# Alignment from both corners in 128 lanes, and early keys whose weights come in pieces between row stores

## The chip, the cores and the metric

The kernel is one program on one core of a Trainium2 chip. The core has five engines with instruction streams of their own: TensorE (PE in the rows, PEld for its weight loads), VectorE (DVE), ScalarE (ACT), GpSimd (POOL) and SyncE (SP, which here issues transfers). They meet through semaphores only. The metric is the device time of one execution in microseconds, and the time asked for is the median of several.

## What is computed

Four layers run on x of 16 x 128 x 256, each a gated cross attention to a context `ctx_1024` of the same shape and a gated feed-forward. Two places matter. Layer 1's feed-forward sends each row to one of eight experts, and while it sorts the rows, keys and values of layer 2's attention are computed ahead for three batches, since they need the context alone. Layer 3's "attention" is dynamic time warping, cut here to its core:

```python
D = _pairwise_euclidean(small, large)          # small: context, large: normalised rows, 128 x 128 per batch
R = _dtw_cost(D)                               # R[i,j] = D[i,j] + min(R[i-1,j], R[i,j-1], R[i-1,j-1])
i_idx, j_idx, valid = _backtrack(R, T1, T2)    # from (127,127); among equals diagonal, then up, then left
expanded = zeros.at[j_idx].add(small[i_idx])   # each row's sum of the context rows that the path pairs with it
```

Layer 3's feed-forward uses ternary weights: each matrix divided by its mean magnitude and rounded to -1, 0 or 1.

## The kernel before

**Alignment** (`warped_alignment`, L2663 to L3104; the second argument `weights` prepares the ternary weights). Four stretches follow one another.

Head: for each of the 16 batches PE transposes the context (L2909) and the normalised rows (L2901) against the identity, POOL and DVE form -2 times the context and its squares, ACT takes the squares of the rows (L2855), and PE accumulates in PSUM one product with a constant matrix (L2917) and two dot products (L2920). DVE adds the rows' norm and clips at zero (`squared`), ACT takes the root (L2863), SP stores the batch's distances to DRAM. PE's order is written out by hand, two batches ahead.

Read-back: four transfers (`read_back`, L2730), two on SP's queue and two on ACT's, bring the distances back in another shape: a lane is one batch and one quarter of 32 columns, 4 x 16 = 64 lanes. The first step waits for the first of them, and steps 9, 17 and 25 for one more each.

Steps: `cost_step` treats one row of the table in two DVE instructions, a minimum (L3003) and a scan along the 32 columns (L3010). Quarter q runs 8 steps behind quarter q - 1, so there are 128 + 24 = 152 steps. After every second step SP sends the right edge of three quarters to the left edge of the next (L2789), and blocks of 16 rows are moved by POOL's queue to a table `costs` in which a partition is one batch and one of NB = 8 blocks. At step 5 R, R being 128 / NB = 16, DVE stops for `weights.scales`, two small instructions (L2375 and the next). The ternary weights follow it: POOL and ACT round, PE transposes twelve groups, ACT copies each out (L2350) and counts `T_out`. PE waits for `T_out` at 12 before it does anything of the trace back.

Trace back: DVE compares the three neighbours (L3041 on), carries a map from each block's last row to its first through 16 rows, walks the blocks with seven chained lookups (L3065), then finds the codes of each row in sixteen more (L3077). PE turns small results between partitions on the way (L2961). ACT and PE then build, batch by batch, the 0-1 matrix by two Signs and multiply it with the context.

**Routing** (`routed_experts`, L3247 to L4038, used for layers 1 and 2; `gated` is layer 2). Per row tile of 128 rows POOL or DVE normalises (L277), SP stores the row, PE transposes it, ACT copies that (L3450), PE makes the logits (L3437), DVE copies them (L3488). The stores and the early weights share SP's queue, whose first lines in layer 1 are

```python
early.load(sp)
for b in range(B):
    sp.wait_ge(s["xn"], b + 1)
    sp.dma_start(dram_rows(x_dram, b), xn[b % 4][:, :])
```

with `early.load` asking for two row tiles, 1 MB of key weights in two transfers, a bias and 1 MB of value weights. `xn` has four buffers. The work ahead is a `KeySite` (L847): fifteen pieces in a fixed order, for each batch a transposition T, keys K0 and K1, values V0 and V1. `fill` is PE's part (L898 for keys, L902 for values), `empty` ACT's copy out of PSUM (L924 for values), `send` the store to DRAM. Pieces 0 to 4 are made beside the logits of tiles 3, 6, 9 and 12 (`beside_logits`), the rest beside the sorting of the rows. The keys have one buffer, hT[0], and the values one, hT[1]. The same space is the experts' own, so ACT and DVE wait (`keys_sent`, `values_sent`) before the first tile (L3822).

## Time and profile before

| | us |
|---|---|
| median of 3 runs | 1556.9 |
| lowest, highest | 1552.32, 1558.84 |
| profiled execution | 1551.98 |
| its span in the trace | 1550.2 |
| PE, PEld, DVE, ACT, POOL busy | 1349.5, 1134.4, 873.2, 769.4, 387.6 |

The trace is of one execution, the profiled one; it lies close to the lowest of the three runs, and 1.8 us of it lie outside the span. Busy time is a sum over stages with different limits. TensorE's clock is shown as the granted share of full speed: near 1.00 is 2.4 GHz, 0.50 is 1.2 GHz. Times within the trace count from the start of the span.

### The profile page before, as it was taken

What the parts mean: (1) busy time and instruction counts of PE and PEld (TensorE: products, weight loads), DVE (VectorE), ACT (ScalarE), POOL (GpSimd) and SP (SyncE); (2) the same over time, 40 slices, a digit from 0 to 9 for tenths busy, and PEclk for the clock granted to TensorE, in tenths of its full rate; (3) what the DMA queues carried; (4) which work ended last, traced back from release to release, by engine and by line L of the source; (5) the groups of instructions that cost most, each with busy time, mean ns of one, the idle gap of its engine ahead of it and who ended that gap; (6) DMA issues with size and microseconds to landing.
All of it is one profiled execution on the core that took longest, in us unless ns stands there. A gap on an engine that the chain in (4) does not pass through costs nothing. (4 is left out here: it accounts for less than half of the span.)

```text
span 1550.2 us, 31871 instructions
## 1 busy us (share of the span) xinstructions
PE 1349.5 (87%) x10589; PEld 1134.4 (73%) x10598; DVE 873.2 (56%) x2230; ACT 769.4 (50%) x1908; POOL 387.6 (25%) x544
## 2 busy tenths in 40 slices
PE   8999878889799999988999989999999998210588
PEld 5888646677689998767888869699999996210355
DVE  6988755656412222207777755623232274688887
ACT  5666474520354443537777753355555433340277
POOL 1000000012032221001222121356666544320141
PEclk9999999999899999999999997799999998655799
DMA  7200000772421117554434422022222354321001
GB/s 222 70 20 15 2 28 19 255 264 42 160 80 38 36 32 229 193 193 138 133 130 135 147 49 82 17 76 93 93 93 94 78 197 163 54 19 8 1 14 41
DMA packets 119253, 145.40 MB, mean 94 GB/s; under 512 B 39248, under 2 KB 96352, under 8 KB 119008
## 3 DMA queue, kind: packets, MB, share of 16 engines
q1 hardware_dynamic: 98048, 94.78, 19.4%
q0 software_dynamic: 10848, 27.88, 6.4%
q10 hardware_dynamic: 10240, 21.24, 3.9%
q8 instruction: 67, 1.10, 0.3%
q14 instruction: 50, 0.41, 0.1%
HBM read 105.22 MB, written 37.49 MB: 92 GB/s over the span
## 5 line engine op out<-in xcount | busy, mean ns | idle before, releaser
L3822 PEld LDWEIGHTS L2f_bank<-L2f_xT,L2f_w_tile 128*128 128x128 f32 x1264 | 154.1, 192 | 7.5 <-ACT L2f_xT L3895 3.5
L3822 PE MATMUL L2f_bank<-L2f_xT,L2f_w_tile 128*128 128x128 f32 x1264 | 154.8, 276 | 3.0 <-ACT L2f_xT L3895 3.0
L3959 DVE TENSOR_TENSOR L2f_hT<-L2f_gate_h,L2f_bank 128x256 f32<-128x256 f32 x79 | 33.3, 421 | 148.9 <-ACT L2f_gate_h L3902 148.9
L1188 ACT ACTIVATE L2x_probs<-L2x_shifted,L2x_top 128x128 f32<-128x128 f32 x256 | 99.0, 388 | 20.9 <-DVE L2x_top L1263 20.9
L1055 POOL TENSOR_TENSOR L2x_probs<-L2x_probs,L2x_inv_sum 128x512 f32<-128x512 f32 x32 | 33.3, 1039 | 264.1 <-DVE L2x_inv_sum L1272 264.1
L3745 POOL DMA_INDIRECT L2f_y_rows<-L2f_xn,L2f_put_row x79 | 78.0, 987 | 55.7 <-DVE L2f_xn L3975 52.1
L3889 ACT COPY L2f_w_tile<-L2f_w_up 128x1024 f32 x79 | 82.7, 1046 | 18.2 <-issue 18.2
L3737 POOL DMA_INDIRECT L2f_rows<-L2f_x_rows,L2f_take_row x79 | 76.8, 972 | 44.9 <-DVE L2f_take_row L3706 21.2
L3822 PEld LDWEIGHTS L1f_bank<-L1f_xT,L1f_w_tile 128*128 128x128 f32 x736 | 85.7, 192 | 2.8 <-ACT L1f_hT L924 1.7
L3822 PE MATMUL L1f_bank<-L1f_xT,L1f_w_tile 128*128 128x128 f32 x736 | 86.0, 275 | 1.5 <-ACT L1f_hT L924 1.5
L3839 PE MATMUL L1f_bank<-L1f_w_down,L1f_hT 128*128 x368 | 83.1, 379 | 0.0
L3839 PE MATMUL L2f_bank<-L2f_w_down,L2f_hT 128*128 x316 | 81.4, 380 | 0.1
L3839 PEld LDWEIGHTS L1f_bank<-L1f_w_down,L1f_hT 128*128 128x128 f32 x368 | 68.2, 190 | 8.4
L3797 DVE TENSOR_SCALAR L1f_hT<-L1f_bank,expert_b 128x128 f32<-128x128 f32 x92 | 26.0, 345 | 81.3 <-PE L1f_bank L3822 81.2
L3795 ACT ACTIVATE L1f_hT<-L1f_bank,expert_b 128x128 f32<-128x128 f32 x92 | 26.3, 367 | 89.1 <-PE L1f_bank L3822 89.1
L3902 ACT ACTIVATE L2f_gate_h<-L2f_bank 128x256 f32<-128x256 f32 x79 | 30.2, 383 | 74.8 <-PE L2f_bank L3822 74.8
L3497 PEld LDWEIGHTS L2f_bank<-L2f_xT_all,sh_gu 128*128 128x128 f32 x512 | 62.4, 200 | 0.8
L3497 PE MATMUL L2f_bank<-L2f_xT_all,sh_gu 128*128 128x128 f32 x512 | 62.5, 283 | 0.0
L1094 PE MATMUL L2x_bank<-L2x_xT,L2x_wq 128*128 128x128 f32 x512 | 60.6, 277 | 0.0
L1094 PEld LDWEIGHTS L2x_bank<-L2x_xT,L2x_wq 128*128 128x128 f32 x512 | 59.4, 194 | 0.7 <-issue 0.7
L1140 PE MATMUL L2x_bank<-L2x_wo,L2x_headsT 128*128 128x256 f32 x256 | 58.0, 380 | 0.7 <-ACT L2x_headsT L1205 0.7
L3839 PEld LDWEIGHTS L2f_bank<-L2f_w_down,L2f_hT 128*128 128x128 f32 x316 | 53.9, 190 | 4.6 <-issue 0.5
(696 smaller groups left out, 3300.2 us busy)
## 6 DMA issues: line engine op xcount, KB each, us to landing
L1f_w_up<-in_L_ffn_w SPq DMA_DIRECT2D x16, 512.0 KB, 8.3
L1f_w_down<-in_L_ffn_w SPq DMA_DIRECT2D x16, 512.0 KB, 9.2
L2x_kT<-L2x_k_ahead SPq DMA_DIRECT2D x16, 512.0 KB, 4.6
L2x_v<-L2x_v_ahead SPq DMA_DIRECT2D x16, 512.0 KB, 3.3
L2f_got<-L2f_y_rows SPq DMA_DIRECT2D x16, 512.0 KB, 4.4
L2x_k_ahead<-L1f_w_tile ACTq DMA_DIRECT2D x11, 512.0 KB, 2.9
L2x_v_ahead<-L1f_w_tile ACTq DMA_DIRECT2D x11, 512.0 KB, 2.6
L2f_w_up<-in_L_ffn_gate_w SPq DMA_DIRECT2D x16, 256.0 KB, 3.7
```

The source lines that it names most:

```text
L1055: nc.gpsimd.tensor_tensor(probs[0][:, :, :], probs[0][:, :, :], inv_sum[:, 0, :][:, :, None].to_broadcast([P, 4, P]), ALU.mult).then_inc(s ...
L1094: last = nc.tensor.matmul(dst[:, i * P:(i + 1) * P], wq[:, k, t * P:(t + 1) * P], xT[j][:, k, :], start=(k == 0), stop=(k == KT - 1))
L1140: last = nc.tensor.matmul(back_bank[:, 0:D], headsT[j][:, i, :], wo[:, i, :], start=(i == 0), stop=(i == KTL - 1))
L1188: x = nc.scalar.activation(probs[c][:, i, :], shifted[c][:, i, :], ACT.Exp, scale=-1.0, bias=top[:, c, i:i + 1], accum_out=total[:, c, i:i ...
L3497: t = nc.tensor.matmul(bank[2 + 2 * j + u][:, f * P:(f + 1) * P], sh_gu[:, u, k, f * P:(f + 1) * P], xT_of(b)[:, k * P:(k + 1) * P], start ...
L3737: pool.indirect_dma_start(out=rows[t % 4][:, :], out_offset=None, in_=x_dram[:, :], in_offset=bass.IndirectOffsetOnAxis(ap=take_row[:, t:t ...
L3745: pool.indirect_dma_start(out=y_dram[:, :], out_offset=bass.IndirectOffsetOnAxis(ap=put_row[:, t:t + 1], axis=0), in_=y[t % 4][:, :], in_o ...
L3822: x = nc.tensor.matmul(products(j, m), w_tile[j][:, at:at + P], xT[j][:, k * P:(k + 1) * P], start=(k == 0), stop=(k == KT - 1))
L3839: x = nc.tensor.matmul(bank[6 + j][:, 0:D], hT[j][:, k * P:(k + 1) * P], cols(w_down, e * (FT * D) + k * D, D), start=(k == 0), stop=(k == ...
L3889: nc.scalar.copy(w_tile[j][:, 0:KT * UP], cols(w_up, e * (KT * UP), KT * UP)).then_inc(q["w_tile"], 1)
L3902: nc.scalar.activation(gate_h[j][:, 0:F], bank[2 + j][:, 0:F], ACT.Silu).then_inc(q["silu"], 1)
L3959: nc.vector.tensor_tensor(hT[j][:, 0:F], gate_h[j][:, 0:F], bank[2 + j][:, F:2 * F], ALU.mult).then_inc(q["h"], 1)
```

## The change

In the alignment a second walk is added from the corner (127,127) backwards, and both walks meet in the middle. The lanes are now batch, direction and quarter: 16 x 2 x 4 = 128. Each direction treats 64 rows, so a quarter needs 64 + 24 = 88 steps, and NB becomes 4, R stays 16. For the turned direction the distances are needed with rows and columns in reverse order, so the two transpositions become f32 matmuls against 0-1 matrices built on POOL: `both_ways` (identity and reversed identity, 256 columns) and `half_turned` (64 columns of the identity, 64 reversed). The norm of the rows is no longer summed by ACT but worked out from variance and deviation, and turned by one PE matmul. The second half of the distances is clipped on ACT (Relu with a bias), the first still on DVE, one after the other. Each read-back becomes two transfers.

After the last blocks PE turns the last row of one direction to the other (two matmuls, `met`), and some twenty DVE instructions find where the cheapest path crosses. The walk has three links. The codes come out in two directions, and one more PE turn (`ordered`) restores one order. The call of `weights.scales` stays at step 5 R.

In the routing, `KeySite` takes the order of its pieces, the buffer of each and a number of chunks as arguments. Layer 1's weights come as sixteen transfers of 128 KB, one behind each row store. DVE empties pieces 0 to 4 in place of ACT, and SP sends what `send` has for them between its stores. The pieces of the three batches are interleaved, with K of batches 1 and 2 and V of batch 2 in one buffer; the emptying of the rest moves in ACT's program, and piece 10 is filled behind the routing matmuls in place of before them. The bias b2 is loaded after the last row store, not the eighth. The other sites load their values in two halves.

```diff
+        for i, piece in self.order:
+            if piece in ("K0", "V0"):
+                j = self.held[i, piece[0]]
+                self.before[i, piece[0]], self.uses[j] = self.uses[j], self.uses[j] + 1
...
+    def load_weights(self, eng, of, chunk):
+        n = 512 // self.chunks
+        at = slice(n * chunk, n * chunk + n)
+        dst = (self.wk if of == "k" else self.wv)[:, :, at]
+        src = self.core.ins[L2_X["w" + of]].rearrange("d n h -> d (n h)").rearrange("(k p) e -> p k e", p=P)[:, :, at]
+        eng.dma_start(dst, src).then_inc(self.s[f"w_{of}{chunk // self.chunks}"], 16)
...
         if i == 0 and not self.loaded:
-            pe.wait_ge(s["w_k" + kind[1] if kind[0] == "K" else "w_v"], 16)
+            pe.wait_ge(s[f"w_{kind.lower()}"], 16 * self.chunks)
...
+        half, j = int(kind[1]), self.held[i, kind[0]]
+        after(dve, s[f"sent{j}"], 16 * self.before[i, kind[0]])
...
+            dve.wait_ge(s["w_b"], 16)
+            x = nc.vector.tensor_tensor(dst.rearrange("p (t c) -> p t c", c=P), bank[:, :].rearrange("p (t c) -> p t c", c=P),
+                                        self.bk[:, 4 * half:4 * half + 4, None].to_broadcast([P, 4, P]), ALU.add)
+        else:
+            x = nc.vector.tensor_copy(dst, bank[:, :])
...
+        half, j = int(kind[1]), self.held[i, kind[0]]
+        after(act, s[f"sent{j}"], 16 * self.before[i, kind[0]])
...
+    def sent(self, eng, j):
+        after(eng, self.s[f"sent{j}"], 16 * self.uses[j])
...
+    H = P // 2
+    HB = 2 * B
+    NB = 4
+    R = H // NB
...
-    STEPS = P + (NQ - 1) * LEAD
+    STEPS = H + (NQ - 1) * LEAD
...
+            for h in range(2):
+                at = q * HB + h * B
+                eng.dma_start(dist3[at:at + B, 1:CW, first:first + H],
+                              dist_dram[:, q * C:(q + 1) * C, h * H:(h + 1) * H]).then_inc(s[f"placed{q}"], 16)
...
+            nc.gpsimd.memset(both_ways[:, :, :], 0.0).then_inc(s["turned"], 1)
+            nc.gpsimd.memset(half_turned[:, :], 0.0).then_inc(s["turned"], 1)
+            pool.wait_ge(s["turned"], 2)
+            nc.gpsimd.affine_select(out=both_ways[:, 0, :], in_=both_ways[:, 0, :], compare_op=ALU.not_equal, fill=1.0,
+                                    base=0, pattern=[[-1, P]], channel_multiplier=1).then_inc(s["turned"], 1)
+            nc.gpsimd.affine_select(out=both_ways[:, 1, :], in_=both_ways[:, 1, :], compare_op=ALU.not_equal, fill=1.0,
+                                    base=1 - P, pattern=[[1, P]], channel_multiplier=1).then_inc(s["turned"], 1)
...
+            def back_half(b):
+                act.wait_ge(s["dots"], b + 1)
+                act.wait_ge(s["x_norm_back"], 2)
+                after(act, s["dist"], b - 1)
+                nc.scalar.activation(sq_dist[b % 2][:, H:P], bank[4 + b % 2][:, H:P], ACT.Relu,
+                                     bias=x_norm[:, 1, b:b + 1]).then_inc(s["sq_back"], 1)
...
-                nc.scalar.copy(xT[b % 2][:, :], bank[b % 2][:, 0:D]).then_inc(s["xT_out"], 1)
+                nc.scalar.copy(xT[b % 2].rearrange("p k h c -> p (k h c)"), bank[b % 2][:, :]).then_inc(s["xT_out"], 1)
...
+                back_half(b)
+                act.wait_ge(s["sq_back"], b + 1)
...
-                    t = nc.tensor.transpose(bank[b % 2][:, k * P:(k + 1) * P], xn[b % 3][:, k * P:(k + 1) * P],
-                                            core.ident[:, :])
+                    t = nc.tensor.matmul(bank[b % 2][:, k * D:(k + 1) * D], xn[b % 3][:, k * P:(k + 1) * P],
+                                         both_ways[:, :, :].rearrange("p h c -> p (h c)"), start=True, stop=True)
...
-                    t = nc.tensor.transpose(bank[2 + b % 2][:, k * P:(k + 1) * P], ctx_all[:, b, k * P:(k + 1) * P],
-                                            core.ident[:, :])
+                    t = nc.tensor.matmul(bank[2 + b % 2][:, k * P:(k + 1) * P], ctx_all[:, b, k * P:(k + 1) * P],
+                                         half_turned[:, :], start=True, stop=True)
...
                 after(pe, s["sq_dist"], b - 1)
+                after(pe, s["sq_back"], b - 1)
                 nc.tensor.matmul(dst, quarter[:, :], ctx_sum[b % 3][:, :], start=True, stop=False)
                 pe.wait_ge(s["xT_out"], b + 1)
-                for k in range(KT):
-                    t = nc.tensor.matmul(dst, xT[b % 2][:, k * P:(k + 1) * P], ctx_neg2[b % 3][:, k * P:(k + 1) * P],
-                                         start=False, stop=(k == KT - 1))
+                for h in range(2):
+                    for k in range(KT):
+                        t = nc.tensor.matmul(dst[:, h * H:(h + 1) * H], xT[b % 2][:, k, h, :],
+                                             ctx_neg2[b % 3][:, k * P + h * H:k * P + (h + 1) * H],
+                                             start=False, stop=(h == 1 and k == KT - 1))
                 t.then_inc(s["dots"], 1)
 
-            stay_warm(core, bank[7], 3)
+            stay_warm(core, bank[7], 2)
+            pe.wait_ge(s["turned"], 6)
...
+            pe.wait_ge(s["sq_back"], B)
             weights.on_tensor(pe, bank)
 
 
             pe.wait_ge(weights.sems["T_out"], 12)
+            pe.wait_ge(s["swap"], 2)
+            pe.wait_ge(c["blocks"], 16 * (NB * NQ + 1))
...
+            pe.wait_ge(c["met"], 2)
+            nc.tensor.matmul(bank[6][0:HB, P:2 * P], last_row[:, :], both_ways[:, 1, :], start=True, stop=True
+                             ).then_inc(c["met"], 1)
...
                              start=True, stop=True)
             nc.tensor.matmul(bank[7][:, 2 * B:3 * B], place_out[:, :, :].rearrange("p k r -> p (k r)"), of_batch[:, :],
                              start=True, stop=True).then_inc(c["placed"], 1)
...
 
             def squared(b):
                 dve.wait_ge(s["dots"], b + 1)
-                dve.wait_ge(s["x_norm"], b + 1)
+                dve.wait_ge(s["sq_back"], b + 1)
...
+            nc.vector.tensor_scalar(temps[:, 1, :], temps[:, 1, :], -LN_EPS, float(D), ALU.add, ALU.mult
+                                    ).then_inc(s["norm_step"], 1)
+            dve.wait_ge(s["norm_step"], 8)
+            nc.vector.tensor_tensor(temps[:, 1, :], temps[:, 1, :], core.rstd[:, :], ALU.mult).then_inc(s["norm_step"], 1)
+            dve.wait_ge(s["norm_step"], 9)
+            nc.vector.tensor_tensor(x_norm[:, 0, :], temps[:, 1, :], core.rstd[:, :], ALU.mult).then_inc(s["x_norm"], 1)
...
             for step in range(1, STEPS + 1):
                 if step % LEAD == 1 and step // LEAD < NQ:
-                    dve.wait_ge(s[f"placed{step // LEAD}"], 16)
+                    dve.wait_ge(s[f"placed{step // LEAD}"], 32)
                 if step == 5 * R:
                     weights.scales(dve, bank)
...
+            dve.wait_ge(c["met"], 1)
+            nc.vector.tensor_copy(last_row[:, :], bank[6][:, 0:HB]).then_inc(c["met"], 1)
             dve.wait_ge(c["iota"], 10)
...
+
+            dve.wait_ge(c["met"], 3)
+            link(nc.vector.tensor_copy(other[:, 0:P], bank[6][0:HB, P:2 * P]))
+            for d in range(2):
+                last = nc.vector.tensor_tensor(step_cost[:, d, :], costs3[0:HB, R, 1:W], other[:, d:d + P], ALU.add)
+            link(last)
+            best, chosen, diagonal = meeting[:, 0:1], meeting[:, 1:2], meeting[:, 2:3]
+            link(nc.vector.tensor_reduce(best, step_cost[:, :, :], AX.XY, ALU.min))
+            link(nc.vector.scalar_tensor_tensor(step_cost[:, :, :], step_cost[:, :, :], best, preferred[:, :, :],
+                                                ALU.is_equal, ALU.mult))
+            link(nc.vector.tensor_reduce(chosen, step_cost[:, :, :], AX.XY, ALU.max))
+            link(nc.vector.tensor_scalar(diagonal, chosen, 1.0, None, ALU.is_gt))
+            link(nc.vector.tensor_tensor(chosen, chosen, diagonal, ALU.subtract))
+            link(nc.vector.tensor_scalar(entry16[:, group[NB - 1]:group[NB - 1] + 1], chosen, forward[:, 1:2], forward[:, 3:4],
+                                         ALU.mult, ALU.add))
...
             for k in range(NB - 1, 0, -1):
                 here, above = group[k], group[k - 1]
-                link(nc.vector.scalar_tensor_tensor(low[:, :], ruler[0:B, 0:P], entry16[:, here:here + 1],
...
+                link(nc.vector.scalar_tensor_tensor(low[:, :], ruler[0:HB, 0:P], entry16[:, here:here + 1],
+                                                    bank[5][0:HB, k * P:(k + 1) * P],
                                                     ALU.is_equal, ALU.mult, accum_out=entry16[:, above:above + 1]))
...
+            nc.vector.tensor_copy(placed[:, :], bank[7][:, B:3 * B]).then_inc(c["placed_out"], 1)
+            dve.wait_ge(c["ordered"], 1)
+            nc.vector.tensor_scalar(bounds[:, 0, :], bank[7][:, 4 * B:5 * B], first_half[:, 3:4], 0.5 * UNIT,
+                                    ALU.subtract, ALU.add)
...
+                            chunks=4,
+                            order=[(0, "T"), (0, "K0"), (0, "K1"), (1, "T"), (0, "V0"), (0, "V1"), (2, "T"), (1, "K0"),
+                                   (1, "K1"), (2, "K0"), (2, "K1"), (1, "V0"), (1, "V1"), (2, "V0"), (2, "V1")],
+                            held={(0, "K"): 0, (0, "V"): 1, (1, "K"): 0, (2, "K"): 0, (1, "V"): 1, (2, "V"): 0})
+            beside_logits = {3: (0,), 6: (1,), 10: (2,), 13: (3, 4)}
...
-                early.load(sp)
+                early.load_rows(sp, 0)
+                early.load_bias(sp)
...
-                if not gated and b == 7:
+                if not gated:
+                    early.load_weights(sp, "kv"[b // 8], b % 8)
+                    if b == 3:
+                        early.load_rows(sp, 1)
+                    for n in beside_logits.get(b - 2, ()):
+                        early.send(sp, n)
+                if not gated and b == B - 1:
...
-                if not gated:
-                    empty_early(act, beside_logits.get(b, ()))
...
+                    for n in beside_logits.get(b - 1, ()):
+                        early.empty_by_vector(dve, n, early_bank(n))
...
-                fill_early(pe, range(6, 11))
+                fill_early(pe, range(6, 10))
...
-                empty_early(act, range(5, 9))
+                act.wait_ge(early.s["out"], 5)
+                empty_early(act, range(5, 8))
...
-                if not gated:
-                    empty_early(act, (9 + n,))
+
+            if not gated:
+                empty_early(act, (8, 9))
...
-                fill_early(pe, range(11, 15))
+                fill_early(pe, range(10, 15))
...
-                empty_early(act, (11, 12))
+                empty_early(act, (10,))
...
-                empty_early(act, (13, 14))
+                empty_early(act, (11, 12, 13, 14))
...
-                early.keys_sent(act)
+                early.sent(act, 0)
```

## Rows read from the trace of the kernel before

**Rows 1.** Timeline, alignment: start us, us, engine line op, out<-in, [idle before <-releaser]
```profile
1303.11 0.59 PE L2909 MATMUL turn<-ident,L3x_ctx 128*128 128x128 f32 x2
...
1326.38 0.71 PE L2920 MATMUL L3x_bank<-L3x_scratch 128*128 128x128 f32 x4 [0.20 <-ACT L3x_scratch L2863]
...
1329.50 0.86 SPq L2730 DMA_DIRECT2D dist_wave<-dist_dram  x2
...
1334.97 0.18 DVE L3003 TENSOR_TENSOR low_wave<-cost_wave 64x32 f32<-64x32 f32 x1 [6.96 <-DMA dist_wave<-dist_dram]
```

**Rows 2.** Timeline, PE alone, one batch of the distances
```profile
1314.62 0.38 PE L2909 MATMUL turn<-ident,L3x_ctx 128*128 128x128 f32 x2
...
1315.28 0.61 PE L2920 MATMUL L3x_bank<-L3x_scratch 128*128 128x128 f32 x4
...
1315.73 0.38 PE L2909 MATMUL turn<-ident,L3x_ctx 128*128 128x128 f32 x2
```

**Rows 3.** Per-line views: xcount, ns min/median/max; last, L2789's landing
```profile
L3003 DVE TENSOR_TENSOR low_wave<-cost_wave x152: 155/184/187, 1335.0 to 1409.0; 64x32 f32<-64x32 f32 x152
...
L2789 SPq DMA_DIRECT2D low_wave<-cost_wave x72: 582/582/737, 1335.9 to 1405.7; - x72
...
DMA to landing us min/median/max: 1.7/1.8/3.2
```

**Rows 4.** Timeline, DVE, trace back
```profile
1412.03 2.29 DVE L3041 TENSOR_TENSOR L3x_scratch<-costs 128x2048 bf16<-128x2048 f32 x1 [2.53 <-DMA costs<-cost_wave]
...
1440.56 0.33 DVE L3065 SCALAR_TENSOR_TENSOR low<-ruler,entry,L3x_bank 16x128 f32<-16x128 f32 x1
...
1444.22 0.16 DVE L3074 TENSOR_SCALAR code<-L3x_bank 128x1 f32<-128x1 f32 x1 [0.73 <-PE L3x_bank L2961]
...
1444.41 0.48 DVE L3077 SCALAR_TENSOR_TENSOR found<-ruler,code,L3x_scratch 128x256 f32<-128x256 f32 x1
```

**Rows 5.** Windows: stretch, us; PE PEld DVE ACT POOL busy; PEclk, DMA, GB/s
```profile
1335.00:1409.50 74.50, 6.20 (x50) 5.38 (x50) 62.88 (x306) 20.17 (x21) 17.76 (x31) 0.50 0.26 19
```

**Rows 6.** Timeline, ternary weights, DVE and ACT
```profile
1373.62 0.15 DVE L2375 TENSOR_SCALAR w_mean<-L3x_bank 128x3 f32<-128x3 f32 x1
...
1392.44 2.05 ACT L2350 COPY w_down<-turn 128x512 bf16<-128x512 bf16 x4 [0.70 <-PE turn L2367]
```

**Rows 7.** Timeline, routing of layer 1
```profile
393.15 0.41 DVE L277 TENSOR_SCALAR L1f_xn<-x,rstd,neg_mean_rstd 128x256 f32<-128x256 f32 x1 [7.09 <-DMA L1f_x_rows<-L1f_xn]
...
398.76 3.76 PE L898 MATMUL L1f_bank<-key_front_turned,L1f_w_tile 128*128 128x128 f32 x16
...
405.10 2.03 PE L898 MATMUL L1f_bank<-key_front_turned,L1f_w_tile 128*128 128x128 f32 x16
...
414.49 0.17 DVE L3488 COPY L1f_logits<-L1f_bank 128x8 f32<-128x8 f32 x1 [0.28 <-PE L1f_bank L3437]
...
435.73 3.65 PEld L3822 LDWEIGHTS L1f_bank<-L1f_xT,L1f_w_tile 128*128 128x128 f32 x32 [1.69 <-ACT L1f_hT L924]
```

**Rows 8.** Windows, routing of layer 1 and of layer 2
```profile
386.50:393.10 6.60, 0.10 (x1) 0.01 (x1) 0.00 (x0) 0.17 (x1) 1.67 (x2) 0.67 0.86 304
...
938.00:942.00 4.00, 4.00 (x23) 4.00 (x22) 2.01 (x6) 2.04 (x7) 0.00 (x0) 0.50 0.57 200
```

**Rows 9.** Timeline, eight loads, 256 columns moved, a 512-column copy
```profile
413.39 0.97 PEld L3437 LDWEIGHTS L1f_bank<-L1f_router,L1f_xT 128*128 128x128 f32 x8 [0.35 <-ACT L1f_xT L3450]
...
1254.66 1.89 PE L3508 MATMUL L2f_bank<-sh_down,L2f_hT 128*128 128x256 f32 x8
...
412.48 0.58 ACT L924 COPY L1f_hT<-L1f_bank 128x512 f32<-128x512 f32 x1 [1.35 <-PE L1f_bank L902]
```

**Rows 10.** Per-line view of the read-backs L2730: landing
```profile
DMA to landing us min/median/max: 5.4/7.1/8.8
```

**Rows 11.** DMA issues: xcount, KB, median us to landing
```profile
L2x_k_ahead<-L1f_hT ACTq DMA_DIRECT2D x3, 512.0 KB, 3.0
```

**Rows 12.** Per-line groups of ACT: xcount, busy us, mean ns, idle before
```profile
L3586 ACT ACT_TABLE_LOAD x1 | 1.3, 1283 | 0.0
```

More of the change, by code:

```diff
@@ L847, with __init__ @@
 class KeySite:
-    def __init__(self, core, tag, keys, n, wk, wv, bk, rows, turned, k, v, loaded=False):
+    def __init__(self, core, tag, keys, n, wk, wv, bk, rows, turned, k, v, loaded=False, order=None, held=None, chunks=1):
         self.core, self.keys, self.n, self.first, self.loaded = core, keys, n, keys.take(n), loaded
@@ L857, in __init__ @@
             self.order += [(i, "K0"), (i, "K1")] + [(i + 1, "T")] * (i + 1 < n) + [(i, "V0"), (i, "V1")]
+        self.chunks = chunks
+        if order:
+            self.order = order
         self.number = {piece: at for at, piece in enumerate(self.order)}
-        self.nk, self.nv = len(k), len(v)
-        self.s = core.sems_in(tag, ["w_k0", "w_k1", "w_v", "w_b", "rows0", "rows1", "filled", "out", "k_sent0", "k_sent1",
-                                    "v_sent0", "v_sent1"])
+        self.held = held or {(i, kind): (kind == "V") * len(k) + i % len(k if kind == "K" else v)
+                             for i in range(n) for kind in "KV"}
+        self.buffers, self.uses, self.before = k + v, [0] * len(k + v), {}
+        for i, piece in self.order:
+            if piece in ("K0", "V0"):
+                j = self.held[i, piece[0]]
+                self.before[i, piece[0]], self.uses[j] = self.uses[j], self.uses[j] + 1
+        self.s = core.sems_in(tag, ["w_k0", "w_k1", "w_v0", "w_v1", "w_b", "rows0", "rows1", "filled", "out"] +
+                              [f"sent{j}" for j in range(len(self.buffers))])
     def load_rows(self, eng, i):
@@ L904, in fill, with empty_by_vector @@
         t.then_inc(s["filled"], 1)
+    def empty_by_vector(self, dve, n, bank):
+        i, kind = self.order[n]
+        nc, s = self.core.nc, self.s
+        dve.wait_ge(s["filled"], n + 1)
+        if kind == "T":
+            nc.vector.tensor_copy(self.turned[i % 2], bank[:, 0:D]).then_inc(s["out"], 1)
+            return
+        half, j = int(kind[1]), self.held[i, kind[0]]
+        after(dve, s[f"sent{j}"], 16 * self.before[i, kind[0]])
+        dst = self.buffers[j][:, half * 512:half * 512 + 512]
+        if kind[0] == "K":
+            dve.wait_ge(s["w_b"], 16)
[3 more added lines that the diff above has]
+            x = nc.vector.tensor_copy(dst, bank[:, :])
+        x.then_inc(s["out"], 1)
     def empty(self, act, n, bank):
@@ L2712, in warped_alignment @@
             "quarter", "cleared", "xn", "xT", "xT_out", "ctxT", "ctx_neg2", "ctx_sq", "ctx_sum", "x_norm", "dots",
-            "sq_dist", "dist", "low", "row"] + [f"placed{q}" for q in range(NQ)] + [f"hand{i}" for i in range(HANDS)])
+            "sq_dist", "sq_back", "dist", "low", "row", "turned", "x_norm_back", "swap"] + [f"placed{q}" for q in range(NQ)] + [f"hand{i}" for i in range(HANDS)])
         c = core.sems_in("L3c", ["blocks", "step", "iota", "leave", "gathered", "enter", "entry", "ways", "turn", "unit",
-                                 "codes", "placed", "bounds", "signs", "mark", "out", "updated"])
+                                 "met", "codes", "placed", "placed_out", "ordered", "bounds", "signs", "mark", "out", "updated"])
         load_of = [i for i, n in enumerate(LOADS) for _ in range(n)]
@@ L2969, in _ @@
                              start=True, stop=True).then_inc(c["placed"], 1)
+            pe.wait_ge(c["placed_out"], 1)
+            nc.tensor.matmul(bank[7][:, 4 * B:6 * B], half_turned[:, :], placed[:, :], start=True, stop=True
+                             ).then_inc(c["ordered"], 1)
             for b in range(B):
@@ new lines, in _ @@
+            link(last)
+            link(nc.vector.tensor_scalar(preferred[:, 1, :], preferred[:, 1, :], 1.0, None, ALU.add))
+            dve.wait_ge(c["met"], 3)
+            link(nc.vector.tensor_copy(other[:, 0:P], bank[6][0:HB, P:2 * P]))
+            for d in range(2):
+                last = nc.vector.tensor_tensor(step_cost[:, d, :], costs3[0:HB, R, 1:W], other[:, d:d + P], ALU.add)
+            link(last)
+            best, chosen, diagonal = meeting[:, 0:1], meeting[:, 1:2], meeting[:, 2:3]
```

173 lines of the change are left out of this document (96 added, 77 removed).

## The prediction

> **What bounds the kernel now.** The page shows a chain of stages that follow one another with barriers between them, so a change is worth what it moves inside its own stage; only two stages are touched: the routing of layer 1 (start to about 436 us) and the alignment of layer 3 (1298 to 1470 us). I read the timeline of both, then the windows over their long stretches for TensorE's clock, then the per-line views of the recurrence and of the transfers beside it.
>
> In the alignment stage the reader sees four stretches in a row. First the distances: PE starts batch 0 at 1303.11 and ends batch 15 at 1326.38 + 0.71 = 1327.1 [rows 1]; in the steady part a batch takes 1315.73 - 1314.62 = 1.11 us and PE has no gap in it [rows 2]. Then the read-back: issued at 1329.50, first step at 1334.97 [rows 1]. Then 152 steps of two DVE instructions [rows 3]; the last block lands and the trace back begins at 1412.03 [rows 4], so a step costs about (1409.5 - 1335.0) / 152 = 0.49 us, while PE runs at the lower level (0.50, 1.2 GHz) and is nearly idle [rows 5]. Last the trace back, all on DVE with short turns to PE [rows 4].
>
> Beside the steps ACT and PE make the ternary weights. They start only when DVE calls the scales, at step 80, 1373.62, and end at 1392.44 + 2.05 = 1394.49 [rows 6]. Today that is 17.5 us before it is needed.
>
> In the routing stage the row normalisation stands still for 7.09 us, because the row stores lie behind 2 MB of early weights on SP's queue [rows 7]. PE cools in that hole: in 386.5 to 393.1 it does 0.10 us of work, the transfers are 86% busy and the mean clock is 0.67 [rows 8]; the first early-key piece then takes 3.76 us, the same piece warm 2.03 [rows 7]. The last logits leave at 414.49, the first expert tile starts at 435.73 [rows 7].
>
> **Alignment, the head (a cost).** Transposes that were one pass become real f32 matmuls against an identity that also turns the order. At the pace of the four 128-column instructions of a dot product, (1315.73 - 1315.28) / 4 = 0.11 us each [rows 2]: the context costs 4 x 0.11 = 0.44 (was 0.22), the rows with 256 moving columns 4 x 0.22 = 0.88 (was 0.22; eight such instructions take 1.89 [rows 9], 0.24 each), the quarter matmul stays 0.22. The dots become eight instructions of 64 columns in place of four of 128. No row has 64 columns. The bounds are half the 128-column pace, 8 x 0.055 = 0.44, and the pace of weight loads with hardly any columns behind them, 0.97 for eight [rows 9]. Each of the eight loads 128 x 128 weights, as in that row, so I take 0.9. A batch is then 0.44 + 0.88 + 0.22 + 0.9 = 2.4 us of PE (1.95 to 2.5) against 1.11. ACT per batch: a copy of 512 columns, 0.58 [rows 9], a rectified half and a root, both shorter, with a turn to DVE between them: under 2 us, so PE bounds, and the two square instructions that ACT loses are worth nothing.
>
> The Trainium skill ("TensorE: Matmul & The Clock Gate", Back-to-back issue gap) lists about 60 cycles for an isolated matmul of up to 64 columns, some 25 ns at the upper level. By it the eight would cost an estimated 0.2 us, a batch 1.7, and the head about 10 us less than below; the row of eight loads speaks against that with 0.12 each [rows 9], and nothing below rests on it.
>
> Sixteen batches are 38.4 us. PE starts an estimated 1.5 us earlier (one of three warm-up matmuls of 512 columns in two passes is dropped, 8 x 0.11 = 0.9 warm, 1.8 at half the clock [rows 2]; the first work of the changed kernel is still at the lower level, which by 3.76 against 2.03 [rows 7] nearly doubles it, +1). End: 1301.6 + 38.4 + 1 + about 0.5 for the mirrored norm and the short first waits = 1341.5, against 1327.1: **+14.5** (8.5 to 17). The six POOL instructions that build the identities run where POOL waits for rstd anyway; uncovered they would cost about a microsecond, since the first transposition waits for them. After the last dots a half on ACT, then a half on DVE, then the root stand in series where DVE and root stood: +0.4.
>
> Read-back: each of four transfers becomes two, with pieces of 256 B in place of 512 B. The first lands 5.4 us after its issue, the last two 7 to 9 [rows 10]. If bytes count, one more issue of 0.43 us is all (0.86 for two [rows 1]); if pieces count, the 3.3 us between the first and the last landing, which is half of the bytes, is paid once more by the first half. I take **+1.3** (0.4 to 3.5). The Trainium skill ("DMA: Bandwidth & Descriptors", Specifications) wants 512 B for full rate and has smaller pieces read and written back; by that alone the sum would go to the 3.5. No row here has pieces of 256 B.
>
> First step: +16.2 (9.3 to 21).
>
> **Alignment, the steps (the gain, and where it stops).** 64 of 152 steps go; 128 lanes cost no more than 64, since an instruction's time is set by the 32 or 33 elements of a lane. 64 x 0.49 = 31.4 us would be saved. But R is 128/8 = 16 before and 64/4 = 16 after, so the scales are still called at step 80, now of 88. From the first step: scales at 1373.62 - 1334.97 = 38.65, weights done 20.87 later at 59.5; the steps end at 43.5 and their blocks land at about 46. The new wait: PE takes the join's first matmul only after the last weight transpose has been copied out (T_out at 12). Behind it on PE stand the join, the trace back's matmuls and all else; DVE waits for `met`. So DVE stands for some 13.5 us, and the steps' gain is cut from 31.4 to 77.06 - 59.5 = 17.5 [rows 1, 4, 6].
>
> Then the join, which is new and in series: two small matmuls at the lower level and about twenty DVE instructions. A PE turn costs 0.73 (1444.22) [rows 4]; while the second one runs DVE does ten tiny ones, 0.16 each and shorter when not chained. Then a copy and two sums of 128 columns, 0.33 each or less, three of 256, 0.48 each, three tiny with chain, 0.2 each [rows 4]: 0.8 + 1.9 + 0.9 + 1.4 + 0.6 = **5.5** (4.5 to 7). Net of the steps: **-12.0**.
>
> The trace back is unchanged in size (16 rows of 128); the walk has 3 links, not 7: 4 x 0.38 = -1.5 (0.33, and the short read of its sum) [rows 4]; the order is restored by a copy, one PE turn and one more DVE instruction: +1.1. Net -0.4.
>
> Alignment in sum: 16.2 - 12.0 - 0.4 = **+3.8** (-3.5 to +9).
>
> **Routing (the gain).** Weights go in sixteen pieces of 128 KB behind the row stores, so the 7.09 us hole closes and with it most of the cold work (1.7 on the first key piece [rows 7]); SP then issues a store and a piece per row tile. DVE takes over five emptyings from ACT, between logits, where it idles. Logits end 9 us earlier (5 to 11): a loop without the hole can cool too, as layer 2's does, PE full and 0.50 in 938 to 942 [rows 8].
>
> New waits. SP, after store 12, waits for K1's emptying before it sends the keys; stores and pieces 13 to 15 are queued behind, and V1's fill waits for these; I give it nothing, since PE has three more logits and V0 to do (up to 1.5 if that cover is gone). ACT: K of batches 1 and 2 now share one buffer, so (2, K0) waits for the send of (1, K), 3.0 us [rows 11]; behind it stand the next pieces, the first expert weights and the transposed rows, and PE's first tile waits for all fifteen pieces. And one piece more (about 2.0 us as the warm one) lies behind the routing matmuls, where PE used to be full before them. Together +2 on the 21.2 us between last logits and first tile [rows 7]. Routing in sum: **-7** (-3 to -9.5). Layer 1's tiles carry that through to the end; the later loads of values in two halves change nothing, as PE was not waiting for them.
>
> **Sum.** -7 + 3.8 = -3.2. The profiled execution took 1552.0 (span 1550.2 and 1.8 around it), so 1548.8; the median of the runs shown, 1556.9, is 4.9 above it, and a timed median is asked for: 1553.7, say **1553**.
>
> **Rivals.** (a) *Narrow matmuls are cheap.* Dots cost 0.44: 14 steady batches x 0.45 = 6 us less, 1547. For it: the moving part is halved. Against: the eight loads [rows 9]. (b) *Slower: SP's hand-off becomes the pace of the steps.* It sends 96 lanes in place of 48 every two steps. Now an issue takes 0.58 of the 0.98 us that two steps take, and it lands in 1.8 [rows 3]; it decides once an issue passes 0.98. If it doubles with its elements to 1.16, 40 pairs to step 80 cost 0.18 each, 7.3 us: 1560. Against: issue times of the other transfers do not follow their size (0.43 for 256 KB [rows 1]). (c) *The routing loop stays cold.* Logits only 4 earlier, net -2: 1558. (d) *Relu and root live in different tables.* 32 loads of 1.28 us [rows 12] make ACT the bound at about 4 us a batch: +20, 1573. Against: layer 1 rectifies on ACT after a load for Exp with no further load.
>
> **How the numbers follow.** Forecast 0.60, (a) 0.13, (b) 0.10, (c) 0.13, (d) 0.04. About 0.5%, 7.8 us, is what a measurement of this kernel can tell from no change. Below 1549: two thirds of (a) (0.09) and a quarter of the forecast, with the routing or the head at its best (0.15): 0.24. Above 1564.7: (d), and half of (b), with the read-back at its upper end: 0.09. The rest 0.67. The range leaves out (d) and the far ends of the others: 1542 to 1563.
>
> **What would show it.** Right: a batch of distances at about 2.4 us with PE full; the first step some 16 us later after the stage's start; scales at step 80 and then DVE idle for over 10 us until the first `met` copy, released by PE after the last copy to w_down; no DVE wait for row stores in the routing, the first key piece near 2 us. Wrong: a batch under 2 us; DVE waits at every few steps for low_wave; table loads between Relu and root; last logits less than 5 us earlier after the stage's start, or the first tile more than 24 us behind them.

## The result, and the profile after

The changed kernel takes 1560.25 us (median of 20 runs, 1552.79 to 1568.18), the kernel before 1554.76 (20 runs, 1549.57 to 1558.84): a ratio of 1.0035, 95% interval 1.0023 to 1.0047, that is 5.4 us slower. The forecast was 1553 in a range of 1542 to 1563, worked out from a gain of 3.2 us. The time lies in the range; the sign is the other one.

The profiled execution of after has a span of 1557.0 us. Its alignment in the timeline (start us, us, engine, line, operation, [idle before <- releaser]); the rows answer to [rows 1, 2, 4, 6]. The line of eight products of 64 columns is the dot products of a batch; L3016 is the join's first matmul:

```profile
1318.60 1.00 PE L2985 MATMUL L3x_bank<-L3x_scratch 128*128 128x64 f32 x8
...
1319.44 0.66 PE L2972 MATMUL turn<-half_turned,L3x_ctx 128*128 128x128 f32 x4
...
1319.94 1.03 PE L2964 MATMUL turn<-both_ways,L3x_scratch 128*128 128x256 f32 x4
...
1320.80 0.38 PE L2981 MATMUL L3x_bank<-L3x_scratch,quarter 128*128 128x128 f32 x2
...
1321.02 1.00 PE L2985 MATMUL L3x_bank<-L3x_scratch 128*128 128x64 f32 x8
...
1341.11 1.00 PE L2985 MATMUL L3x_bank<-L3x_scratch 128*128 128x64 f32 x8
...
1351.54 0.19 DVE L3086 TENSOR_TENSOR low_wave<-cost_wave 128x32 f32<-128x32 f32 x1 [7.71 <-DMA dist_wave<-dist_dram]
...
1392.70 0.15 DVE L2408 TENSOR_SCALAR w_mean<-L3x_bank 128x3 f32<-128x3 f32 x1
...
1397.17 0.24 DVE L3093 TENSOR_TENSOR_SCAN cost_wave<-low_wave,dist_wave 128x33 f32<-128x33 f32 x1
...
1411.54 2.06 ACT L2383 COPY w_down<-turn 128x512 bf16<-128x512 bf16 x4 [0.70 <-PE turn L2400]
...
1413.65 0.63 PE L3016 MATMUL L3x_bank<-swap,costs 32*128 32x32 f32 x2 [0.86 <-ACT w_down L2383]
...
1414.38 0.19 DVE L3134 COPY last_row<-L3x_bank 128x32 f32<-128x32 f32 x1 [16.97 <-PE L3x_bank L3016]
...
1418.95 2.29 DVE L3166 TENSOR_TENSOR L3x_scratch<-costs 128x2048 bf16<-128x2048 f32 x1
```

Read it from the top. From one batch's dot products to the next it is 1321.02 - 1318.60 = 2.42 us with PE full, where it was 1.11. The last dot product ends at 1342.1, the first step starts at 1351.54, the last of 88 steps ends at 1397.4. Then DVE stands for 16.97 us. What releases it is PE's first matmul of the join, and PE in turn was released by the last copy of the ternary weights (0.86 <- ACT w_down), which ends 20.90 us after the scales at 1392.70. The trace back starts at 1418.95, 6.9 us later than in [rows 4].

The routing of layer 1, timeline again, rows that answer to [rows 7]; L917 is a piece of the early keys, L921 one of the early values (V1), L3965 the first expert tile:

```profile
390.41 3.76 PE L917 MATMUL L1f_bank<-key_front_turned,L1f_w_tile 128*128 128x128 f32 x16
...
404.42 1.24 PE L3578 MATMUL L1f_bank<-L1f_router,L1f_xT 128*128 128x8 f32 x8
404.73 0.43 SPq L895 DMA_DIRECT2D L1f_w_tile<-in_L_xattn_Wv  x1
...
408.72 3.31 PE L921 MATMUL L1f_bank<-L1f_w_tile,key_front_turned 128*128 128x512 f32 x4 [3.06 <-issue]
...
412.90 0.29 DVE L3777 COPY L1f_work<-L1f_bank 128x128 f32<-128x128 f32 x1 [3.65 <-PE L1f_bank L3688]
...
432.98 5.44 PE L3965 MATMUL L1f_bank<-L1f_xT,L1f_w_tile 128*128 128x128 f32 x32 [2.35 <-ACT L1f_hT L960]
```

The windows over V1 (columns as in [rows 5]), and the issues of the value pieces (KB, median us to landing):

```profile
408.70:412.90 4.20, 4.18 (x11) 2.37 (x12) 0.52 (x2) 0.59 (x1) 0.00 (x0) 0.59 0.31 117
```
```profile
L1f_w_tile<-in_L_xattn_Wv SPq DMA_DIRECT2D x8, 128.0 KB, 3.3
```

The 7.09 us hole is gone and the last logits leave PE at 405.66. But the last value piece is only issued at 404.73, behind the last row store, and such a piece lands 3.3 us later in the median. PE stands 3.06 us before V1; "issue" says that the profile names no releaser, and `v_pairs` below tests the piece. PE does V1 in 3.31 us at a mean granted clock of 0.59, where it takes 1.88 to 1.96 at the upper level, and the counting of the rows is queued behind V1 on PE, so DVE's sorting waits 3.65 us. The first expert tile starts at 432.98. Both stages in numbers, each counted from its first warm-up matmul (379.04 here, 381.75 before; 1297.78 and 1297.86):

| us | before | after |
|---|---|---|
| routing: end of the last logits | 32.70 | 26.62 |
| routing: start of the first expert tile | 54.01 | 53.94 |
| routing: first matmul of layer 2 | 311.32 | 313.40 |
| alignment: first step | 37.11 | 53.76 |
| alignment: first step to trace back | 77.06 | 67.41 |
| alignment: trace back to the first matmul of the feed-forward | 63.76 | 63.62 |

In this pair of traces the routing gives nothing at the first tile and is 2.1 us behind at layer 2, and the alignment loses 6.9. The spans differ by only 6.8 because after was 2.7 us ahead when the routing began, most of it from the end of layer 0's attention, which the change does not touch: the same four matmuls take 2.08 us there in the trace of before (at 178.47) and 1.13 in that of after (at 178.96).

### The profile page after: what moved, and what is told of

Same layout as the page of the kernel before. It is cut to its first block and busy times, and to the rows that moved or that the text cites. A ratio compares the mean times of both kernels' runs of the same rounds, so it can differ in the third digit from the quotient of the medians.

```text
span 1557.0 us, 31939 instructions
## 1 busy us (share of the span) xinstructions
PE 1369.4 (88%) x10728; PEld 1154.1 (74%) x10728; DVE 855.0 (55%) x2130; ACT 772.3 (50%) x1881; POOL 381.3 (24%) x534
## 3 DMA queue, kind: packets, MB, share of 16 engines
q8 instruction: 68, 1.11, 0.3%
## 5 line engine op out<-in xcount | busy, mean ns | idle before, releaser
L3965 PEld LDWEIGHTS L2f_bank<-L2f_xT,L2f_w_tile 128*128 128x128 f32 x1264 | 154.1, 192 | 7.5 <-ACT L2f_xT L4038 3.5
L3965 PE MATMUL L2f_bank<-L2f_xT,L2f_w_tile 128*128 128x128 f32 x1264 | 154.8, 276 | 3.1 <-ACT L2f_xT L4038 3.1
L3965 PEld LDWEIGHTS L1f_bank<-L1f_xT,L1f_w_tile 128*128 128x128 f32 x736 | 87.3, 195 | 3.7 <-ACT L1f_hT L960 2.6
L3965 PE MATMUL L1f_bank<-L1f_xT,L1f_w_tile 128*128 128x128 f32 x736 | 87.6, 278 | 2.4 <-ACT L1f_hT L960 2.4
L3880 POOL DMA_INDIRECT L2f_rows<-L2f_x_rows,L2f_take_row x79 | 76.9, 974 | 44.9 <-DVE L2f_take_row L3849 21.3
```

Source lines behind the costliest of these rows:

```text
L3880: pool.indirect_dma_start(out=rows[t % 4][:, :], out_offset=None, in_=x_dram[:, :], in_offset=bass.IndirectOffsetOnAxis(ap=take_row[:, t:t ...
L3965: x = nc.tensor.matmul(products(j, m), w_tile[j][:, at:at + P], xT[j][:, k * P:(k + 1) * P], start=(k == 0), stop=(k == KT - 1))
```

## The experiments

**One part alone.** Two kernels take half of the change each: `route_only` is the kernel before with `KeySite` and `routed_experts` of after, `align_only` the kernel before with `warped_alignment` of after.

> The kernel before with the change in the routing and the early keys alone. Theory C (the logits end 5.8 us earlier, but PE then waits for the last value piece, works cold, and is the bound up to the first expert tile): within 3 us of the kernel before, 1553 to 1557. Theory D (the gain of 7 is there): about 1548.

Measured 1553.17 us, ratio to before 0.9996 (0.9980 to 1.0012): -0.6 us, in an interval from -3.1 to +1.9. Theory C holds; a gain of 7 is out.

> The kernel before with the change in the alignment alone (routing and early keys as before). Theory C (the whole loss lies in the alignment, the routing gives about nothing): 6.8 us above the kernel before by the traces, about 1561.5. Theory D (the routing does win some 7 us, and the alignment loses that much more than its stage shows): about 1567.

Measured 1561.03, ratio 1.0040 (1.0022 to 1.0059): +6.2 us. Theory C holds again; the two halves add to +5.6, the whole is +5.4. In the trace of `align_only` the routing is that of before, and yet the last logits leave 35.40 us after the start of the stage, not 32.70. Its timeline and the windows over its second key piece (columns as in [rows 5]):

```profile
399.06 3.76 PE L898 MATMUL L1f_bank<-key_front_turned,L1f_w_tile 128*128 128x128 f32 x16
...
406.37 3.76 PE L898 MATMUL L1f_bank<-key_front_turned,L1f_w_tile 128*128 128x128 f32 x16
```
```profile
402.60:409.90 7.30, 7.30 (x36) 7.00 (x35) 1.49 (x6) 2.15 (x7) 0.00 (x0) 0.50 0.25 84
```

The second piece took 3.76 where [rows 7] has 2.03. Here the granted clock is 0.50 up to 409.90, 27.9 us after the start of the stage; in the trace that the forecast was made from it was 0.98 over 402.30 to 405.10, from 20.6 us after the start. Of four traces with the routing of before, three are of the later kind (`before_scales8`, `align_only`, `align_scales8`: logits at 35.41, 35.40, 34.89, tile at 56.69, 56.70, 56.18), and the one of [rows 7] is the fast exception. Against the mean of the four, 34.6, the logits of the changed routing (after, `route_only`, `scales8`, `turn_pass`: 26.62, 28.11, 26.62, 26.62) come 7.6 earlier. The way from there to the first tile is 21.3 in all four of before and 25.2 to 27.8 in these four, 5.4 more in the mean. The tile is 2.2 earlier, layer 2's first matmul 0.8, which agrees with the 0.6 of the timed runs.

The 1.4 us between these two are lost in two of the four traces, after and `scales8`. There the first tile itself is slow, 5.44 and 5.25 us for 32 products in place of 3.81, and from its start to layer 2 it is 259.5 and 259.2, against 256.9 to 257.8 in the six others.

**The place of the scales.** One line of the changed kernel, and the same in the kernel before:

```diff
-                if step == 5 * R:
+                if step == 8:
```

> The changed kernel with one edit: DVE calls the scales at step 8 of 88, not at step 80. Theory A (DVE's wait of 16.97 us before the join is for the last copy of the ternary weights): the weights are ready some 21 us after step 8, long before the steps end, the wait shrinks to the landing of the last block, about 3 us after the last step, and the run is 13 us shorter than the changed kernel, about 1547, 0.5% below the kernel before. Theory B (the wait is for the blocks or for the join's own matmuls, and the weights only happen to end at the same moment): no difference from the changed kernel, 1560.

Measured 1547.5, ratio to before 0.9956 (0.9937 to 0.9975): 12.3 us below the changed kernel, and below the kernel before. Its timeline around the join:

```profile
1356.53 0.15 DVE L2408 TENSOR_SCALAR w_mean<-L3x_bank 128x3 f32<-128x3 f32 x1
...
1402.33 0.60 PE L3016 MATMUL L3x_bank<-swap,costs 32*128 32x32 f32 x2 [25.72 <-DMA costs<-cost_wave]
...
1403.03 0.19 DVE L3134 COPY last_row<-L3x_bank 128x32 f32<-128x32 f32 x1 [3.52 <-PE L3x_bank L3016]
```

The same matmul is now released by the landing of the last block, and DVE's wait is 3.52 in place of 16.97. Theory A is shown, B is out.

> The kernel before with the scales at step 8 of 152. If the place of the call binds only where the steps are few (theory A), nothing changes, 1555, as the weights end 17.5 us before they are needed. If an early start of the weights helps or hurts for another reason (ACT's and PE's work beside the steps), the run moves by more than 3 us.

Measured 1553.63, ratio 0.9997 (0.9975 to 1.0020). With 152 steps the place of the call is free; it became a cost by the change, which left it at step 80.

> The change in the alignment alone with the scales at step 8, routing as before. Theory C (the routing part gives about nothing): 13 below 1561, about 1548, the same as the changed kernel with early scales. If the routing part does give 7: about 1554.

Measured 1548.38, ratio 0.9958 (0.9941 to 0.9976), the same as with the routing of after. Theory C holds a third time.

**The last value pieces.**

```diff
-                    early.load_weights(sp, "kv"[b // 8], b % 8)
+                    if b < 8:
+                        early.load_weights(sp, "k", b)
+                    elif b < 12:
+                        early.load_weights(sp, "v", 2 * (b - 8))
+                        early.load_weights(sp, "v", 2 * (b - 8) + 1)
```

> The changed kernel with the eight value pieces sent two at a time behind row stores 8 to 11, in place of one behind each of 8 to 15. Theory E (PE's wait of 3.06 us before V1, and the cold work behind it, come from the last value piece that is issued after the last row store): the wait goes, V1 runs warm, the first expert tile comes 4 to 5 us earlier after the stage's start, about 1555.5. Theory F (PE would have stood there for another reason, or the larger transfers delay the row stores as much): no difference from the changed kernel, 1560.

Measured 1558.1, ratio 1.0023 (1.0007 to 1.0039). Timeline:

```profile
407.63 1.24 PE L3582 MATMUL L1f_bank<-L1f_router,L1f_xT 128*128 128x8 f32 x8
408.72 1.96 PE L921 MATMUL L1f_bank<-L1f_w_tile,key_front_turned 128*128 128x512 f32 x4
...
432.24 3.81 PE L3969 MATMUL L1f_bank<-L1f_xT,L1f_w_tile 128*128 128x128 f32 x32 [0.47 <-issue]
```

The wait is gone, V1 runs at the upper level in 1.96, and so does the first tile (3.81 for 32 in place of 5.44). The tile comes 50.19 us after the stage's start, 3.8 earlier than in the trace of after. The mechanism E is shown. Its worth is less sure. By the ratios it is 1.9 us, and their intervals overlap. By four traces with the pairs (`v_pairs` and the three kernels below that have them) against the four above, the way from the last logits to the tile is 24.1 in place of 26.7, and layer 2's first matmul comes 3.6 earlier, as no first tile of these four is slow.

> The changed kernel with both edits, scales at step 8 and value pieces in pairs. If the two gains are of different stages and add: 12.75 and 2.15 below the changed kernel, about 1545.3. If the earlier routing is given back in the layers between: 1547.5, as with the scales alone.

Measured 1543.69, ratio 0.9935 (0.9908 to 0.9962), 3.3 us below the scales alone by the ratios. The intervals overlap here too, but the sign is the same.

**The head.** The reordering transpositions in the transpose mode of the kernel before:

```diff
-                    t = nc.tensor.matmul(bank[b % 2][:, k * D:(k + 1) * D], xn[b % 3][:, k * P:(k + 1) * P],
-                                         both_ways[:, :, :].rearrange("p h c -> p (h c)"), start=True, stop=True)
+                    for h in range(2):
+                        t = nc.tensor.transpose(bank[b % 2][:, k * D + h * P:k * D + (h + 1) * P],
+                                                xn[b % 3][:, k * P:(k + 1) * P], both_ways[:, h, :])
...
-                    t = nc.tensor.matmul(bank[2 + b % 2][:, k * P:(k + 1) * P], ctx_all[:, b, k * P:(k + 1) * P],
-                                         half_turned[:, :], start=True, stop=True)
+                    t = nc.tensor.transpose(bank[2 + b % 2][:, k * P:(k + 1) * P], ctx_all[:, b, k * P:(k + 1) * P],
+                                            half_turned[:, :])
```

> The changed kernel with the reordering transpositions in TensorE's transpose mode, as the kernel before has them, with the 0-1 matrices in the identity's place; the rows take two of 128 columns for each half. Theory G (real f32 matmuls make the head longer: a batch is bound by PE, 2.42 us): four transpositions for the rows and two for the context cost 0.66 in place of 1.32, a batch takes 1.8 to 2.0 us, the first step comes 7 to 10 us earlier, the run is 1550 to 1553. Theory H (the turn between ACT and DVE sets the batch, PE is only filled up): a batch stays near 2.4 and the run near 1560.

Measured 1554.4, ratio 1.0006 (0.9987 to 1.0024): 4.5 us below the changed kernel by the ratios, less than theory G's 7 to 10. A steady batch is even shorter than G says, but the head is not sixteen of them. Timeline and windows:

```profile
1302.04 2.01 ACTq L2344 DMA_DIRECT2D w_raw<-in_L_ffn_w_down  x1
1304.15 0.59 ACT L2925 COPY L3x_scratch<-turn 128x512 f32<-128x512 f32 x1 [3.84 <-issue]
...
1304.79 1.97 PE L2986 MATMUL L3x_bank<-L3x_scratch 128*128 128x64 f32 x8 [3.02 <-ACT L3x_scratch L2925]
...
1314.74 1.00 PE L2986 MATMUL L3x_bank<-L3x_scratch 128*128 128x64 f32 x8
...
1316.46 1.00 PE L2986 MATMUL L3x_bank<-L3x_scratch 128*128 128x64 f32 x8
```
```profile
1304.00:1310.00 6.00, 5.21 (x25) 5.21 (x26) 2.08 (x6) 2.80 (x7) 1.99 (x4) 0.51 1.01 353
```

A batch takes 1.72. Early in the head ACT stands 3.84 us while it issues the three loads of the raw weights, PE idles 3.02 us behind it, and the next 6 us run at 1.2 GHz (0.51). In the trace of after the same loads hold ACT for 2.54 us and PE for only 0.33: the longer batch covered them. From the first context transposition to the last dot product it is 35.4 us (40.8 in after), not 27.5.

The three edits together, `all_three`:

> The changed kernel with the three edits together: scales at step 8, value pieces in pairs, reordering transpositions in the transpose mode. If the three costs are of different stretches and do not hide one another: 12.75, 2.15 and 5.85 below the changed kernel's 1560.25, about 1539.5, 1% below the kernel before. If a shorter head only makes DVE wait for the sum of the weights' magnitudes at step 8, or meets ACT as the bound, less is left of the last: 1543.5, as without it.

Measured 1538.07, ratio 0.9905 (0.9883 to 0.9928), 20.2 us below the changed kernel by the ratios. The three edits alone come to 18.7 by the ratios, and 20.75 were expected from their medians. The costs lie in different stretches and add. On top of these three, `all_three_late` moves the loads of the raw weights:

```diff
-                if b == 0:
+                if b == 6:
                     weights.load(act)
```

> The three edits together, and ACT issues the three loads of the raw weights after the root of batch 6 in place of batch 0. With the shorter transpositions alone the head took 35.4 us from the first context transposition to the last dot product, though a steady batch took 1.72 us, 27.5 for sixteen. Theory I (the rest is ACT standing at its own issue of these loads while the queue is full of the context and the first stores, by which PE idles some 3 us and falls to 1.2 GHz for the next batches): the issue is quick later on, PE keeps its clock, the head shrinks by 4 to 7 us and the run is 1531 to 1534. Theory J (PE falls for want of work at the start of the stage whatever ACT does, or the stall only moves to batch 6): no difference from the three edits together, 1538.

Measured 1534.04, ratio 0.9875 (0.9852 to 0.9898): 4.7 us less by the ratios, whose intervals just overlap; it is the best of all, 1.25% below the kernel before. The reason is not quite that of theory I. First PE's row in `all_three`, then the rows of `all_three_late`:

```profile
1311.38 1.97 PE L2986 MATMUL L3x_bank<-L3x_scratch 128*128 128x64 f32 x8 [2.27 <-ACT L3x_scratch L2925]
```
```profile
1315.13 1.58 ACTq L2344 DMA_DIRECT2D w_raw<-in_L_ffn_w_down  x1
1316.80 0.58 ACT L2925 COPY L3x_scratch<-turn 128x512 f32<-128x512 f32 x1 [2.43 <-issue]
...
1317.44 1.10 PE L2986 MATMUL L3x_bank<-L3x_scratch 128*128 128x64 f32 x8 [1.59 <-ACT L3x_scratch L2925]
```

The third issue still takes 1.58 and ACT still stands 2.43 (3.09 in `all_three`), though the context landed 8 us before, so a queue full of the context is not what makes the issue slow: the stall moves to batch 6, as theory J says. But PE's idle time is 1.59 and not 2.27, the eight products behind it take 1.10 and not 1.97, the next 6 us run at a granted clock of 1.00 and not 0.50, and the head takes 31.0 us in place of 35.2. The idle time and the two batches behind it make 3.8 of these 4.2: 2.27 + 6.65 us in `all_three`, 1.59 + 3.56 in `all_three_late`. What sets the length of the issue, and why ACT and PE lose less at batch 6, stays open.

## Why the prediction was right or wrong

The alignment was right in its mechanism and 2.4 us short in size. The sign turned in the routing, and there mostly on one term: the wait of V1's fill for the last value pieces, to which the prediction gave nothing.

**What bounds the kernel** held: stages in a row, and a change worth what it moves in its own.

**The head** was right. PE per batch: dots 1319.44 - 1318.60 = 0.84 (0.9 was taken, bounds 0.44 and 0.97), context 0.50 (0.44), rows 0.86 (0.88), quarter 0.22; in sum 2.42 (2.4). The dots ended 15.1 us later in the stage (14.5). Eight instructions of 64 columns take 0.105 each, near the 0.12 of the eight loads in [rows 9]. The Trainium skill's 25 ns for an isolated matmul of so few columns ("TensorE: Matmul & The Clock Gate", Back-to-back issue gap) is not seen here, where each brings its own 128 x 128 weights. Rival (a) falls. `turn_pass` adds that PE did bound the batch.

**The read-back** was right: from the last dot product to the first step 9.43 in place of 7.88, +1.55 against +1.7 (1.3, and 0.4 for the halves in series). The first step came 16.65 later in its stage (16.2). Rival (d) falls: no table load stands between Relu and root.

**The steps** were short by 2.5 us. From the first step to the scales it took 41.16, not 38.65. The per-line views and the wait view (us in total, times, longest) of after:

```profile
L3086 DVE TENSOR_TENSOR low_wave<-cost_wave x88: 164/193/195, 1351.5 to 1396.9; 128x32 f32<-128x32 f32 x88
...
L2840 SPq DMA_DIRECT2D low_wave<-cost_wave x40: 589/590/1074, 1352.5 to 1393.4; - x40
...
DMA to landing us min/median/max: 1.8/1.8/4.8
```
```profile
DVE cost_wave L3093 <- DMA low_wave<-cost_wave: 1.6, 1, 1.6
```

One early hand-off landed after 4.8 us where the slowest of [rows 3] took 3.2, and DVE waited 1.6 for it; before it waited 0.5 once. That is 1.1 of the 2.5. The rest is the step itself: without these waits 0.500 in place of 0.483, as DVE's minimum takes 193 ns with 128 lanes, 184 with 64. "128 lanes cost no more" was almost right. Rival (b) falls: a hand-off issue still takes 0.59 and lands in 1.8. What the slow hand-off waited for was not tried; it comes in other traces of this alignment too (a wait of 1.7 to 1.9 in `align_only`, `v_pairs`, `turn_pass`, `scales8`), and the read-back's own transfers were still landing then, up to 10.6 us after their issue.

**The new wait** was right and is the main finding: the weights bind, 20.90 us after the scales (20.87). DVE stands 16.97; the 13.5 of the prediction counts from the landing of the blocks, and from the last step its own numbers give 16. The first step to the trace back takes 67.41 where 59.5 + 5.5 = 65.0 was forecast; the difference is the 2.5 above. The join took 5.35 (5.5, though the terms written down add to 5.6). The trace back gained 0.1, not 0.4. The alignment in sum: +6.9 in the traces, +6.2 timed, forecast +3.8.

**The routing** is where the sign was lost: -7 forecast, -0.6 measured. The step that failed is the wait of V1's fill for pieces 13 to 15. I saw it and gave it nothing, "since PE has three more logits and V0 to do"; SP issues the last piece 0.9 us before PE is done with these. The upper bound of 1.5 was too low as well: PE idles 3.06 and works on at a mean clock of 0.59 over the next 4.2 us. By the four traces each, the late piece costs 2.6 us on the way to the first tile and about 1 more behind it, where the first tile was slow in two of them; `v_pairs` takes the wait away. The sign of being wrong that the prediction had named for this is there: the first tile starts 27.3 us behind the last logits, more than 24. The other new waits, priced at 2, were 24.1 - 21.3 = 2.8. The 9 us on the logits were 7.6 by the four traces each, and 6.1 against the trace the forecast was made from: the hole was closed, but the first key piece, expected near 2 us, took 3.76 as before. Rival (c) named the end (routing near -2) by another way, logits that stay cold.

**The level.** The profiled execution of before had a fast routing, 54.01 where three others need 56.2 to 56.7. That part of the 4.9 us between it and the median was in the stage that I was pricing. The alignment's first step moves as much between traces of one code: it comes 34.2 to 37.9 us after the start of the stage in three traces with the alignment of before and 51.5 to 53.8 in six with the changed one; the means differ by 16.4. And the median that the forecast started from, 1556.9 of three runs, is 2.1 above that of twenty. This brought the forecast nearer to the measured time, by luck: the sum itself missed by 8.6 us, from -3.2 to +5.4.

**The chances.** Within 0.5% was given 0.67, and 0.35% is within; that the time fell inside it does not speak for the sum. Its sign was carried by a gain of which one wait had been called covered without counting what PE had left to do.

## What to carry to other kernels

When a loop is shortened, look for what is called at a fixed step of it and runs beside it: it keeps its length, and here one line (the scales at step 8) is worth 12 us, more than all that the change was priced at. When a wait is closed ahead of a full engine, count what that engine has to do up to the next barrier, and where its operands are issued: a transfer that rides behind the last store arrives after the last store. And price a term from more than one execution where the clock is between its two levels in it.

## What the runs showed of the hardware

- The same code gets its clock back at different times from one execution to the next. In the routing of before the second key piece took 2.03 us in one trace and 3.45 to 3.76 in three others, 2.2 to 2.7 us at the first expert tile.
- TensorE's transpose mode takes a 0-1 matrix that reorders in place of the identity, at 0.11 us for 128 columns of f32 (four in 0.43 to 0.44 us in `turn_pass`), where the trace of after has two instructions for each real f32 product. The Trainium skill ("TensorE: Matmul & The Clock Gate", Part 4: PE-mode transpose) describes it with the identity.
- ACT stands 2.4 to 3.8 us when it issues three loads of 1 MB in a row, also (2.43) when the context's loads have landed 8 us before. An idle PE of 3.02 us behind it was followed by 6 us at 0.51, one of 2.27 by 6 us at 0.50, one of 1.59 us by 6 us at 1.00.
